# Remainder passes one item later in TensorE's order, and fifteen instead of eighteen gathers ahead of the first remainder, in a recommender kernel on one core

**Profile.** One profiled execution on the slowest core, in us unless ns is written; L12 is line 12 of the kernel. 1 busy time (PEld: TensorE's weight loads), 2 busy tenths in 40 slices (PEclk: granted clock), 3 DMA queues, 4 the chain that ended last, 5 costly groups with the idle time before them and its releaser, 6 DMA issues.

```text
span 2494.7 us, 32447 instructions
## 1 busy us (share of the span) xinstructions
PE 2397.2 (96%) x8188; PEld 1521.5 (61%) x8188; DVE 2265.1 (91%) x2500; ACT 1775.6 (71%) x2445; POOL 1968.5 (79%) x1207
## 2 busy tenths in 40 slices
PE   0599999999999999999999999999999999999999
PEld 0356666666666666666666666666666666666666
DVE  0579999999999999999999999999999999999984
ACT  1567777777777777777777777777777677777764
POOL 6769798787979878797887878798787888866560
PEclk9799999999999999999999999999999999999999
DMA  2545544454544545455454545444454544544330
GB/s 63 146 107 128 129 124 126 119 138 114 127 127 121 128 119 132 117 123 134 121 128 119 134 117 124 131 121 127 119 133 117 124 131 115 128 122 124 90 94 11
DMA packets 194592, 296.36 MB, mean 119 GB/s; under 512 B 41315, under 2 KB 55907, under 8 KB 194382
## 3 DMA queue, kind: packets, MB, share of 16 engines
q1 hardware_dynamic: 174582, 290.81, 42.6%
q0 software_dynamic: 19968, 5.15, 3.3%
q10 hardware_dynamic: 8, 0.01, 0.0%
HBM read 285.98 MB, written 9.84 MB: 119 GB/s over the span
## 4 chain that ended last, share of the span: by engine, by line
PE 69%; POOL 13%; issue 8%; DVE 6%; ACT 3%; DMA 1%; SPq 0%; DVEq 0%; ACTq 0%; POOLq 0%
PE acc L998 65%; POOL p_lo L486 8%; POOL emb L475 6%; DVE prod L829 3%; ACT hid L564 2%; DVE d_lo L840 1%; DVE prod L809 1%; PE x_rep L976 1%; ACT p_hi L594 1%; ACT direct L577 0%; DVE stage L835 0%; PE hid L1047 0%; ACT d_hi L602 0%; PE acc L1063 0%; PE hid L1048 0%
## 5 line engine op out<-in xcount | busy, mean ns | idle before, releaser
L486 POOL TENSOR_TENSOR p_lo<-prod,p_hi 128x1024 fp32r<-128x1024 f32 x576 | 1368.2, 2388 | 298.4 <-ACT p_hi L594 292.8
L829 DVE TENSOR_TENSOR prod<-hid,x_copy 128x1024 f32<-128x1024 f32 x1024 | 1226.6, 1214 | 28.2 <-POOL p_lo L486 9.6
L998 PE MATMUL acc<-prod,w_sb 128*128 128x512 f32 (+1 forms) x2688 | 1229.0, 593 | 1.0 <-ACT direct L577 1.0
L998 PEld LDWEIGHTS acc<-prod,w_sb 128*128 128x128 f32 (+1 forms) x2688 | 504.3, 189 | 464.5 <-issue 425.8
L564 ACT ACTIVATE hid<-acc,b_sb 32x512 f32<-32x512 f32 x1024 | 659.7, 644 | 153.3 <-DVE prod L829 110.2
L475 POOL DMA_INDIRECT emb<-tbl_in,ids_tile x624 | 597.4, 957 | 159.2 <-issue 139.0
L594 ACT ACTIVATE p_hi<-prod 128x1024 fp32r<-128x1024 f32 x576 | 608.0, 1056 | 125.3 <-DVE prod L829 120.7
L998 PE MATMUL acc<-p_hi,w_hi 128*128 128x512 f32 x1152 | 555.2, 482 | 19.1 <-ACT direct L577 11.2
L602 ACT ACTIVATE d_hi<-stage 128x512 fp32r<-128x512 f32 x512 | 305.2, 596 | 252.0 <-DVE stage L835 246.9
L998 PE MATMUL acc<-p_hi,w_lo 128*128 128x512 f32 x1152 | 452.4, 393 | 0.0
L840 DVE TENSOR_TENSOR d_lo<-stage,d_hi 128x512 fp32r<-128x512 f32 x512 | 350.1, 684 | 79.5 <-ACT d_hi L602 79.3
(11 more groups left out here) (67 smaller groups left out, 723.8 us busy)
## 6 DMA issues: line engine op xcount, KB each, us to landing
x_copy<-x_scratch SPq DMA_DIRECT2D x1280, 128.0 KB, 3.5
x_shift<-x_scratch SPq DMA_DIRECT2D x441, 234.0 KB
emb<-tbl_in,ids_tile POOLq DMA_INDIRECT x624
x_scratch<-x_t SPq DMA_DIRECT2D x64, 78.0 KB
x_scratch<-x_t SPq DMA_DIRECT2D x64, 40.0 KB
z_scratch<-z SPq DMA_DIRECT2D x32, 64.0 KB
x_copy<-w_split_in SPq DMA_DIRECT2D x1, 1664.0 KB
x_copy<-z_scratch SPq DMA_DIRECT2D x2, 768.0 KB, 5.9
```

Source lines behind the costliest of these rows:

```text
L486: nc.gpsimd.tensor_tensor(p_lo[:, at, :, :], prod[:, pos, :, :], p_hi[:, at, :, :].bitcast(F32), ALU.subtract).then_inc(lo_ready, 1)
L829: nc.vector.tensor_tensor(prod[:, slot, :, :], left.unsqueeze(1).to_broadcast([P, PAIR, COLS]), x_copy[:, r % XC, pair * PAIR:(pair + 1) * ...
L998: return nc.tensor.matmul(bank, w, rhs, start=first, stop=last)
```

**Old kernel.**

| what | us |
|---|---|
| time, median of 3 runs | 2496.87 (2496.3 to 2498.21) |
| the profiled execution, its own time | 2496.56 |
| its span in the profile | 2494.7 |
| TensorE busy with matmuls | 2397.2 |
| VectorE busy | 2265.1 |
| GpSimd busy | 1968.5 |
| ScalarE busy | 1775.6 |
| TensorE busy in the window 75 to 90 us | 3.69 of 15 |
| TensorE busy in the window 110 to 130 us | 10.08 of 20 |
| TensorE busy in the window 200 to 1000 us | 798.48 of 800 |
| TensorE busy in the window 1000 to 2000 us | 999.36 of 1000 |

**Task.**

```python
for i, S in enumerate([128, 128, 128]):
    Wr = Ws[i].reshape(39, Fk, S)
    out = relu(einsum('bfd,bgd,fgs->bsd', x, h, Wr) + bs[i])
    if i != 2:
        h, direct = out[:, :64], out[:, 64:]
    else:
        direct = out
    outs.append(direct)
z = sum(concatenate(outs, axis=1), axis=-1)
h = concatenate([z, dense_ctx], axis=1)
h = maximum(h @ W_top1 + b_top1, 0)
h = maximum(h @ W_top2 + b_top2, 0)
y = h @ W_top3
```

**Patch.** TensorE no longer makes the two `p_lo` passes of a P slot right behind the four `p_hi` passes. A new function gives its order: the `p_lo` passes stand behind the next item (a whole slot, a D tile, or the `p_hi` passes of the next P slot), except that an open remainder goes ahead of the last item of the layer, so that the last item still closes the group. What hangs on a slot (`after_slot`: the transposes and layer 0 of a later block, in the first two steps) now follows its `p_hi` passes. On GpSimd, the second set of gathers is shared out as 15, 9 and 15 over the time ahead of the first step, the first step and the second step, instead of 18, 6 and 15.

```diff
--- before.py
+++ after.py
@@ -64,7 +64,7 @@
 P_RING = 4
 D_RING = 4
 GATHERS = (12, 12, 11, 4)
-EARLY_GATHERS = (18, 6, 15)
+EARLY_GATHERS = (15, 9, 15)
 SCR = 4
 XC = 2
 
@@ -134,6 +134,29 @@
     if open_tile:
         order.append(("rest", *open_tile))
     assert not tiles and order[-1] == ("slot", SLOTS[layer] - 1)
+    return order
+
+
+def tensor_order(layer):
+
+
+    order, open_lo = [], None
+    for what, i, *tile in vector_order(layer):
+        if what == "mult":
+            continue
+        kind = KINDS[layer][i]
+        final = i == SLOTS[layer] - 1
+        if final and open_lo is not None:
+            order.append(("lo", open_lo))
+            open_lo = None
+        order.append(("hi" if kind == "P" else "tile" if kind == "D" else "whole", i, *tile))
+        if open_lo is not None:
+            order.append(("lo", open_lo))
+            open_lo = None
+        if kind == "P":
+            open_lo = i
+    if open_lo is not None:
+        order.append(("lo", open_lo))
     return order
 
 
@@ -998,11 +1021,11 @@
                     return nc.tensor.matmul(bank, w, rhs, start=first, stop=last)
 
 
-                order = [item for item in vector_order(layer) if item[0] != "mult"]
-                for n, (_, i, *tile) in enumerate(order):
+                order = tensor_order(layer)
+                for n, (what, i, *tile) in enumerate(order):
                     kind = KINDS[layer][i]
                     start, stop = n == 0, n == len(order) - 1
-                    if kind in "FN":
+                    if what == "whole":
                         wait_multiplied(pe, layer, m, i)
                         slot = prod_at(layer, r, i)
                         tiles = min(PAIR, K0 - i * PAIR) if layer == 0 else PAIR
@@ -1013,18 +1036,20 @@
                                 w, rhs = w_sb[:, WHOLE_W.index((layer, i)), k, :], prod[:, slot, k, :]
                             last = product(w, rhs, start and k == 0, stop and k == tiles - 1)
                         last.then_inc(whole_used if kind == "N" else first_used, 1)
-                    if kind == "P":
+                    if what in ("hi", "lo"):
                         e = SPLIT_W.index((layer, i))
                         at = slots_before("P", layer, r, i) % P_RING
+                    if what == "hi":
                         pe.wait_ge(hi_ready, slots_before("P", layer, m, i + 1))
                         for k in range(PAIR):
                             product(w_hi[:, e, k, :], p_hi[:, at, k, :], start and k == 0)
                             product(w_lo[:, e, k, :], p_hi[:, at, k, :])
+                    if what == "lo":
                         pe.wait_ge(lo_ready, slots_before("P", layer, m, i + 1))
                         for k in range(PAIR):
                             last = product(w_hi[:, e, k, :], p_lo[:, at, k, :], False, stop and k == PAIR - 1)
                         last.then_inc(split_used, 1)
-                    if kind == "D":
+                    if what == "tile":
                         e, k = SPLIT_W.index((layer, i)), tile[0]
                         at = (slots_before("D", layer, r, i) * PAIR + k) % D_RING
 
@@ -1032,7 +1057,7 @@
                         product(w_hi[:, e, k, :], d_hi[:, at, :], start)
                         product(w_lo[:, e, k, :], d_hi[:, at, :])
                         product(w_hi[:, e, k, :], d_lo[:, at, :], False, stop).then_inc(tile_used, 1)
-                    if kind != "D":
+                    if what in ("whole", "hi"):
                         after_slot(i)
 
             def mlp1(c):
```

**Predicted.** TensorE was taken as the bound from 200 us, leaving idle time at the start to win: 2496.9 - 6.5 (chain) - 1.5 (hidden waits) = 2489 us, 0.3% faster, range 2484.5 to 2494.

**Effect.** The kernel needs nearly the same time, 0.26% less.

| | before | changed kernel |
|---|---|---|
| median, us | 2497.54 | 2490.81 |
| ratio to before, 95% interval | | 0.9974 [0.9964, 0.9985] |
| lowest and highest of the comparison | 2496.30, 2498.21 | 2487.66, 2493.26 |
| the profiled execution, its own time | 2496.56 | 2493.00 |
| its span | 2494.7 | 2491.2 |

The kernel is 6.7 us faster, 0.26%. Its times lie 5.6 us apart, those of before 1.9 us, and the profiled execution is one of the slower ones: it gained only 3.6 us. One further execution of the changed kernel, at 8905.95 us, was in a slow state and is left out of these figures; no profile of it was kept.

The account below looks back on a forecast made before the run.

Parts of the forecast that it names:

- TensorE is the bound from 200 us on, and nothing but short waits can be won there: TensorE from 200 us: busy 798.48 of 800 and 999.36 of 1000 us; no pass added or removed, only short waits winnable.
- The 1.5 us forecast for hidden waits: TensorE's p_lo waits outside the starting chain, 6.7 of 14.0 us: the later order hides perhaps 1.5 us of them.
- The first remainder comes 3.7 us earlier: GpSimd at the start: three fewer gathers, 1.24 us each, bring the first p_lo 3.7 us forward, to about 84.6.
- the third remainder: GpSimd's third p_lo, ready at about 82.2 + 6.97 = 89.2 us; GpSimd's further remainders limit how far the next items move.
- The whole slot's 2.6 us go into the wait: TensorE, first wait for a remainder: it meanwhile does the slot that stood behind it, 2.6 us at the low clock.
- The chain moves by 6 to 7 us: Next block's layer 0, ScalarE's hidden-row reads, TensorE's start at 120.92: 3.7 + 2.6 = 6.3 us earlier; 6.5 in the sum.
- a way to no gain at all: Shifted-row loads or ScalarE's order land no earlier, moved gathers delay second-step remainders: about 2497 us; within 0.2% had chance 0.19.
- The gathers left behind the first step end at about the same time: GpSimd behind the first step: six gathers instead of three end at about the same time as before.

**Why the prediction was right, and which step of it was too simple.**

**The main cause.** The kernel became 6.7 us faster because TensorE's first wait for a remainder, 7.33 us long and ended at 88.35 us, near the start of the work, is nearly gone (0.48 us), and the chain behind it moved forward. Two separate parts of the change did this: three gathers fewer on GpSimd ahead of the first remainder, alone 3.5 us in the time (2492.88 against 2496.36), and the whole slot that TensorE does while it waits, with the later order alone, 3.3 us (2493.07). Their sum, 6.8 us, fits the whole, but each gain is known only to about 2 us either way, so a partial overlap stays possible. A second comparison of the whole change gave 6.5 us (2491.96 against 2498.47).

**TensorE is the bound from 200 us on, and nothing but short waits can be won there: right.** In the changed kernel it is busy for 798.63 of 800 us and 999.71 of 1000 us in the same two windows, against 798.48 and 999.36 before. How much the later order brings behind the first steps stays open: with it in the first two blocks only, the kernel took 2491.90 us, within the noise of the whole change, while the stretch between the second step's transposes and the dense network was on average 1.3 us shorter in the four profiles that have the later order there than in the four that don't. The 1.5 us forecast for hidden waits is right only in part. From 130 us to the dense network the waits for remainders did fall, from 6.7 us to 4.8 and 5.2 in two profiles of the changed kernel, but 0.8 us of that comes back: the wait just ahead of the dense network grew from 1.90 to 2.68 and 2.66 us.

**The first remainder comes 3.7 us earlier: right.** It did by 3.8 us, 84.51 against 88.35; the third remainder was ready at about 89.2, as forecast.

**The whole slot's 2.6 us go into the wait: right.** With the later order alone the wait fell from 7.33 to 3.91 us, by 3.4 us, as the slot is recorded there at 3.62 us, all at the lower clock; the transposes of the next block came 2.7 us earlier (95.44 against 98.17).

**The chain moves by 6 to 7 us: right in its links, too large by a varying amount.** The forecast was 3.7 + 2.6 = 6.3 us at the end of the next block's layer 0, at ScalarE's reads of the hidden rows behind it and at TensorE's start at 120.92 us, behind its long wait for ScalarE; the sum took 6.5. Two profiles of the changed kernel show 3.0 and 5.8 us there (2.9 and 5.5 counted from the first transposes of each profile). The links held: in all eight profiles taken of the kernels and their variants, that start follows the first of ScalarE's reads by 16.11 or 16.12 us. What the sum left out is that VectorE, released 3.8 us earlier by GpSimd, has to wait for the loads of the next block's shifted rows: 3.49 us in one profile (until 89.21), 2.63 us in the other (until 88.09). TensorE's next transposes need VectorE's products with these rows, and start 0.11 us behind them (93.40 and 92.28 us). In the kernel before that wait was hidden under the wait for the remainder. The prediction named these loads only as a way to no gain at all, and priced them at the whole gain instead of at a part. Moved ahead of the write of block 1's rows in the changed kernel, with block 0's rows as data, the loads let the start come at 113.63 us and the time was 2487.36 us, 9.0 below the runs of before beside it (2496.36); the same move in the kernel before changed nothing (2497.67 against 2498.47, ratio 0.9998 [0.9989, 1.0007]).

**TensorE's clock was no term of the sum, and it moves single executions by 1 to 2 us.** Where the late loads left TensorE a gap of 2.53 us, the granted clock fell (0.77 in the stretch from 95 us) and layer 0 took 7.83 us; with a gap of 1.65 us the clock stayed at 1.00 and layer 0 took 6.17. So the landing time of a load can count twice. The clock also gave something: with the whole slot done in the wait, TensorE ran at full clock right behind the first remainder (1.00 in the stretch 85 to 90 us), where the kernel before still had 0.50 behind it (89 to 91 us). With the shifted rows loaded earlier, the way from the first remainder to the transposes took 6.20 us; in the kernel before it took 9.82, or 7.19 without the 2.63 us of the whole slot. That is 1.0 us more gain than the forecast's 6.3.

The same choice between the two levels stands ahead of the dense network, which takes 54.69 us to the last matmuls where the clock holds and 56.25 where it falls to the lower level for about 3 us. Among eight profiles it held in four, that of the kernel before among them, and fell in both of the changed kernel; the gap's length did not tell, as it fell after 1.90 us in one and held after 2.67 us in another. What decides it stays open. The Trainium skill, TensorE: Matmul & The Clock Gate, in Part 1: The HAM clock gate, says that the point at which the clock changes varies between executions of one kernel. The traces agree: behind the same wait of 9.47 us, the whole slot took 1.99 us, start to start, in one profile of the changed kernel and 1.85 in the other. The same part puts matmuls of 512 columns 426.7 ns apart at the lower clock and 215.7 ns at full clock; here they stand 0.43 and 0.23 us apart, so the first agrees and the second is slightly longer.

**The gathers left behind the first step end at about the same time: wrong, at no cost.** Six gathers instead of three ended at 109.58 us instead of 106.12, although the step before them had moved forward, and GpSimd began the second step's remainders 2.5 us after their rounded products were there (108.51 against 106.04, in the second profile of the changed kernel). TensorE started on that step only at 115.10 us there, and waited for none of them in it.

**The size.** Forecast 8.0 us of gain (2497 to 2489), measured 6.7 and 6.5; the time of 2490.81 lies in the range of 2484.5 to 2494. The chain was priced above the better of the two profiles (6.5 us against 5.8), with nothing taken off for executions like the other (3.0 us), and the 1.5 us for hidden waits elsewhere came out at about half. That the total comes near is in part luck, as errors of opposite sign stand in it: the late loads took 1.5 and 4.3 us from the chain in the two profiles, and the clock, which was no term, gave it 1.0.

**What to carry to other kernels.**

When a wait at the start of a static schedule is removed, look for the transfer that lands under that wait: it sets how much of the gain is kept. Here it took about 2.4 of 9.0 us by the medians, whose intervals overlap, and 1.5 and 4.3 us of the chain in two profiles. If a kernel is bound by TensorE everywhere but in its first steps, the gain of a reordering can be read from those steps, by following one later instruction through both traces; take more than one trace of each kernel, as a clock that rises later in one execution looks like a gain of 1.4 us in the other. Doing other work in the wait and shortening what is waited for need not exclude each other, as long as the wait is longer than both together: here 3.7 and 2.6 us out of 7.33.

**What the runs showed of the hardware.**

Gathers on GpSimd that follow one another start 1.25 us apart throughout, so three of them in front of a remainder are worth 3.7 us. The shifted rows' loads were issued at nearly the same time in two profiles of the changed kernel (from 77.41 and 77.26 us) and were there at 89.21 and 88.09 us, with the DMA engines at a share of 1.04 in the stretch 85 to 90 us in both.

The times of the changed kernel spread over 5.6 and 3.9 us in two comparisons, those of before over 1.9, 3.9 and 3.0 us in three. It would be natural that a transfer no longer hidden passes its variation on to the time, but this isn't shown: with the later order alone, where VectorE did not wait for these loads, the times spread over 4.3 us, and with the fewer gathers alone, where it waited 2.87 us, over 2.8.
